# Scores in four 64x64 tiles with two masked key copies, and a preparation in another order with means by products with ones

## What was changed

Scores: the two halves of the partitions now hold tokens of their own (two gathers of 64 partitions), the masks select one of two key tokens and one of four query rows, and each of 8 blocks is four 64x64 products. Preparation: the key and value means are taken by eight products with ones on TensorE rather than by two pair sums on GpSimd and four products; the mode maps go through F rather than T; units use other PSUM tensors and another order; five low parts of units are copied by ScalarE rather than three; the low part of one query weight goes from GpSimd to VectorE; and orders on all engines change.

```diff
-BANKS = [0, 1, 2, 3, 1, 3, 2, 3]
+BANKS = [0, 1, 0, 1, 3, 0, 3, 2]
-BY_POOL = [0, 1, 4]
-TURNED = [3, 4, 5]
-OPEN = 3
+BY_POOL = [0, 1]
+TURNED = [1, 2, 3, 4, 5]
+OPEN = 2
...
-    c[p, C_MQ + p % 16 // 4] = 1
-    c[p, C_MK + p % 4] = 1
+    c[p, C_MQ + p % 8 // 2] = 1
+    c[p, C_MK + p % 2] = 1
...
-        KB = sb("KB", [P, B, S, D])
+        KB = sb("KB", [P, B, 2, D])
...
-                    sp.dma_start(qkc[:, :, :, :].rearrange("p i b d -> p i (b d)"),
-                                 scratch[w].rearrange("i g (rs b) d -> (g rs) i (b d)", b=B)).then_inc(s["qk_in"], 16)
+                    for h in range(2):
+                        sp.dma_start(qkc[64 * h:64 * h + 64, :, :, :].rearrange("p i b d -> p i (b d)"),
+                                     scratch[w].rearrange("i g (x h b) d -> h (g x) i (b d)", h=2, b=B)[h]).then_inc(s["qk_in"], 16)
...
-                    pool.wait_ge(wkv_in, 16)
-                    for i, pair in enumerate(kv_pairs):
-                        link0(g.tensor_tensor(pair, wsum[:, 4 * i:4 * i + 2, GD:], wsum[:, 4 * i + 2:4 * i + 4, GD:], ALU.add))
-                    pool.sem_inc(kv_summed, 1)
...
-                    for q in range(S):
+                    for q in range(2):
                         m = a_.activation(KB[:, :, q, :], qkc[:, 1, :, :], ACT.Copy, scale=mask_k[:, q:q + 1])
...
+                def scores_of(b):
+                    for r in range(0, R, 2):
+                        for h in range(2):
+                            half_ = slice(64 * h, 64 * h + 64)
+                            m = mm(T[32 * r:32 * r + 64, 512 * h + 64 * b:512 * h + 64 * b + 64],
+                                   QA[half_, b, r:r + 2, :].rearrange("p r d -> p (r d)"),
+                                   KB[half_, b, :, :].rearrange("p s e -> p (s e)"), start=True, stop=True, skip_group_check=True)
+                    return m
...
                     for b in range(B):
-                        m = mm(T[:, P * b:P * b + P], QA[:, b, :, :].rearrange("p r d -> p (r d)"),
-                               KB[:, b, :, :].rearrange("p s e -> p (s e)"), start=True, stop=True)
+                        m = scores_of(b)
                     m.then_inc(s["s_done"], 1)
...
-                    for i in range(4):
-                        m = mm(HT[:, 0:512], ones[:, :], kv_pairs[i // 2][:, i % 2, :], start=(i == 0), stop=(i == 3), skip_group_check=True)
-                    m.then_inc(mean_done, 1)
+                    for k in ks:
+                        m = mm(HT[:, 0:512], ones[:, :], wsum[:, k, GD:], start=(k == 0), stop=(k == K - 1), skip_group_check=True)
+                    if K - 1 in ks:
+                        m.then_inc(mean_done, 1)
...
                     expert(0)
                     expert(1)
-                    expert(2)
                     mean()
-                    for n in range(3):
-                        less_mean(n)
-                    whole(3)
+                    kv_mean(range(0, 4))
+                    less_mean(0)
+                    less_mean(1)
                     low_powers()
-                    kv_mean()
-                    less_high(3)
-                    whole(4)
+                    less_high(1)
+                    kv_mean(range(4, K))
                     high_powers()
                     turned_powers()
-                    less_high(4)
-                    q_mean()
+                    whole(2)
+                    whole(3)
+                    less_high(2)
+                    q_mean(range(0, 6))
+                    less_high(3)
+                    q_mean(range(6, K))
...
                     keys(1)
+                    h_high(2, 0)
                     h_by_token(2, htok[0])
+                    exponential(1)
                     values(1)
-                    exponential(1)
```

More of the change, by code:

```diff
@@ L157, in tower @@
         mask_q = cst[:, C_MQ:C_MQ + R]
-        mask_k = cst[:, C_MK:C_MK + S]
+        mask_k = cst[:, C_MK:C_MK + 2]
         with ExitStack() as early:
@@ L170, in tower @@
             mrow = sb("mrow", [N, L], F32R, early)
-            kv_pair = sb("kv_pair", [P, L], F32, early)
+            sb("gap__", [P, L], F32, early)
             arg, turns = sb("arg", [P, HEAD, Z_ALL], F32, early), sb("turns", [P, HEAD, Z_ALL], F32, early)
@@ L185, in tower @@
             c2w = sb("c2w", [P, K, 2, N], F32R, under_keys)
-        KB = sb("KB", [P, B, S, D])
+        KB = sb("KB", [P, B, 2, D])
+        sb("keys_rest", [P, B * 2 * D])
         pm, pt = sb("pm", [P, R, K, C]), sb("pt", [P, R, K, C])
@@ L221, in tower @@
                    for i in range(2)]
-        cls_scratch = nc.dram_tensor("cls_scratch", (2, G, 16, D), F32, kind="Internal").ap()
+        cls_scratch = nc.dram_tensor("cls_scratch", (2, G, 8, D), F32, kind="Internal").ap()
         GD = G * D
@@ L250, in part_of @@
             return wsum[:, ks, at], wh[:, ks, at], wl[:, ks, at], mean.unsqueeze(1).to_broadcast([P, many, at.stop - at.start])
-        kv_pairs = [t.rearrange("p (k n) -> p k n", k=2) for t in (ksum[:, 1, :], kv_pair[:, :])]
         const_in, a_in, b_in, cls_in, small_in, maps_in, wkv_in = (
@@ L265, in tower @@
             sem(n) for n in ("gated", "lora_summed", "lora_shift", "lora_scaled", "ones_ready", "neg_ready", "opened"))
-        ksum_ready, kv_summed, wq_summed, bias_summed, small_ready = (
-            sem(n) for n in ("ksum_ready", "kv_summed", "wq_summed", "bias_summed", "small_ready"))
+        ksum_ready, wq_summed, bias_summed, small_ready = (
+            sem(n) for n in ("ksum_ready", "wq_summed", "bias_summed", "small_ready"))
         mean_done, mean_hi, mean_lo = sem("mean_done"), sem("mean_hi"), sem("mean_lo")
+        clst_in = sem("clst_in")
         unit_rest, unit_lo_copied, negid_ready = sem("unit_rest"), sem("unit_lo_copied"), sem("negid_ready")
@@ L279, in tower @@
                  c_ready hi2_done lo2_done otok_read var2_ready h2b_ready f0_done f1_done y0_done y_ready
-                 y_out filled cls_var cls_biased cls_split cls_added cls_ready cls_spread cls_product cls_moved cls_rows cls_out f2_done y2_done dve_passed sp_passed dve_chain act_chain pool_chain""".split()
+                 y_out filled cls_var cls_biased cls_split cls_added cls_ready cls_spread cls_product cls_moved cls_rows cls_out f2_done y2_done dve_passed sp_passed pe_passed dve_chain act_chain pool_chain""".split()
         s = {n: sem(n) for n in names}
@@ L346, in turn_qk @@
                     if later(n, 2):
-                        wait("qk_in", 16 * (n - 1))
+                        wait("qk_in", 2 * 16 * (n - 1))
                     sp.dma_start(scratch[w].rearrange("i g t d -> t (i g) d"),
@@ L360, in turn_cls @@
                     sp.dma_start(cls_scratch.rearrange("i g t d -> t (i g) d"),
-                                 qk[0:16, :].rearrange("p (i d) -> p i d", d=D)).then_inc(s["qk_written"], 16)
+                                 qk[0:8, :].rearrange("p (i d) -> p i d", d=D)).then_inc(s["qk_written"], 16)
                     wait("qk_written", 16)
-                    sp.dma_start(qkc[:, :, 0, :], cls_scratch.rearrange("i g t d -> (g t) i d")).then_inc(s["qk_in"], 16)
+                    sp.dma_start(qkc[0:64, :, 0, :], cls_scratch.rearrange("i g t d -> (g t) i d")).then_inc(s["qk_in"], 16)
+                    sp.dma_start(qkc[64:128, :, 0, :], cls_scratch.rearrange("i g t d -> (g t) i d")).then_inc(s["qk_in"], 16)
                 def store(n):
@@ L386, in weights @@
                     sp.dma_start(part[:, :, :], maps).then_inc(maps_in, 16)
+                    sp.dma_start(clst[:, :], cls.rearrange("(a k) -> a k", k=K)).then_inc(clst_in, 16)
                     for k in range(RING):
@@ L551, in queries @@
                 def queries(n):
-                    pool.wait_ge(s["qk_in"], 16 * (n + 1))
+                    pool.wait_ge(s["qk_in"], 2 * 16 * (n + 1))
                     if later(n):
@@ L559, in cls_queries @@
                 def cls_queries():
-                    pool.wait_ge(s["qk_in"], 16)
+                    pool.wait_ge(s["qk_in"], 2 * 16)
                     g.tensor_tensor(QA[:, 0, :, :], qkc[:, 0, 0, :].unsqueeze(1).to_broadcast([P, R, D]),
@@ L589, in start @@
                     first_powers()
+                    pool.wait_ge(s["powers_ready"], 1)
                     for n in BY_POOL:
                         part_low(n)
+                    pool.wait_ge(part_lo, len(PARTS) - len(BY_POOL))
                     query_bias()
+                    scale_first(0, cls_var1, cls_rs1)
                     term(2)
-                    scale_first(0, cls_var1, cls_rs1)
                     powers_first(2)
@@ L651, in h_transposed, with h_whole, h_high @@
                     a_.activation(hh[w][:, :, :], hw[w][:, :, :], ACT.Copy).then_inc(s["hi_done"], 1)
+                def h_whole(n, w):
+                    act.wait_ge(s["tok_done"], n)
+                    a_.activation(hw[w][:, :, :].rearrange("p k (r c) -> p r k c", r=R),
```

(165 more changed lines are left out.)

5 lines of the change are left out of this document (1 added, 4 removed).

## What the kernel has to compute

```python
h = _L0_tok_ref(A_abslog, A_phase, x, 1024)          # rows by powers of complex modes
h = concatenate([broadcast(cls_tok), h], axis=1)
h = h + attn(layernorm(h)); h = h + ffn(layernorm(h))

def attn(x):                                         # D = 32, 32 heads, 8 key/value heads
    q, k, v = x @ Wq + bq, x @ Wk + bk, x @ Wv + bv  # [b, s, D, heads]
    k, v = repeat(k, 4, axis=-1), repeat(v, 4, axis=-1)
    scores = einsum('bsdh,bseh->bsde', q, k) / sqrt(D)
    return einsum('bsde,bseh->bsdh', softmax(scores), v).reshape(..., EMB)

def ffn(x):                                          # 16 experts of rank 16, folded into W
    return x @ W.T + bias + sum_e(w[e] * (x @ A[e].T) @ Bf[e].T)
```

## Where the time went without the edit

| what | value |
|---|---|
| median of 3 runs | 521.97 us (521.87 to 522.34) |
| the profiled execution | 523.93 us |
| its span on the core | 522.1 us |
| TensorE busy | 499.4 us (96%) |
| VectorE busy | 403.3 us (77%) |
| ScalarE busy | 220.5 us (42%) |
| GpSimd busy | 250.0 us (48%) |

### Its profile

The page is one execution under the profiler, slowest core; times in us unless marked ns, Lnnn a source line. Parts: engine busy times, 40 slices in busy tenths (PEclk is TensorE's granted clock), DMA queues, the critical chain, the costliest instruction groups (busy, mean ns, idle before and its releaser), DMA issues.

```text
span 522.1 us, 11361 instructions
## 1 busy us (share of the span) xinstructions
PE 499.4 (96%) x4599; PEld 457.9 (88%) x4599; DVE 403.3 (77%) x513; ACT 220.5 (42%) x294; POOL 250.0 (48%) x196
## 2 busy tenths in 40 slices
PE   4989889889999999999999999999999999999997
PEld 2435487879999999999999999999999999999997
DVE  6999974698878786768886776777777879796684
ACT  5356634625251646261615552525252525243520
POOL 0138960416775737386757283616171525250324
PEclk9989989999999999999999999999999999999999
DMA  8983002020303030303030302121212121212111
GB/s 341 405 312 100 11 4 49 5 41 22 72 15 78 14 79 12 83 10 83 10 81 12 69 24 63 32 62 33 62 31 62 31 55 35 51 30 49 34 41 52
DMA packets 50397, 34.68 MB, mean 66 GB/s; under 512 B 35984, under 2 KB 44560, under 8 KB 49840
## 3 DMA queue, kind: packets, MB, share of 16 engines
q1 hardware_dynamic: 50064, 33.79, 22.9%
q10 hardware_dynamic: 288, 0.26, 0.2%
HBM read 21.30 MB, written 12.75 MB: 65 GB/s over the span
## 4 chain that ended last, share of the span: by engine, by line
PE 84%; DVE 10%; DMA 2%; issue 2%; ACT 2%; DVEq 0%; SPq 0%; ACTq 0%
PE F L907 30%; PE Q L907 26%; PE T L925 6%; PE T L971 5%; PE HT L934 3%; PE F L1061 2%; PE Q L1030 1%; PE F L1007 1%; PE HT L1061 1%; DVE pm L1277 1%; PE F L1018 1%; PE T L1061 1%; PE T L1020 1%; DMA lora_a<-in_fa 1%; DVE pm L1253 1%
## 5 line engine op out<-in xcount | busy, mean ns | idle before, releaser
L907 PE MATMUL F<-fh,hh 128*128 128x256 f32 x504 | 104.3, 287 | 0.0
L907 PE MATMUL F<-fl,hh 128*128 128x256 f32 x504 | 101.6, 282 | 0.0
L907 PE MATMUL Q<-wh,hh 128*128 128x256 f32 x384 | 89.0, 297 | 0.0
L556 POOL TENSOR_TENSOR QA<-qkc,cst 128x1024 f32<-128x1024 f32 x16 | 34.8, 2173 | 103.8 <-DMA qkc<-qk_scratch 90.6
L907 PE MATMUL Q<-wl,hh 128*128 128x256 f32 x384 | 83.1, 282 | 0.0
L907 PEld LDWEIGHTS F<-fh,hh 128*128 128x128 f32 x504 | 77.7, 189 | 1.6
L907 PEld LDWEIGHTS F<-fl,hh 128*128 128x128 f32 x504 | 77.8, 189 | 0.0
L713 ACT ACTIVATE hh<-hw 128x512 fp32r<-128x512 f32 x32 | 20.2, 632 | 115.9 <-DVE hw L1375 114.5
L907 PE MATMUL F<-fh,hl 128*128 128x256 f32 x504 | 67.7, 287 | 0.0
L907 PEld LDWEIGHTS Q<-wh,hh 128*128 128x128 f32 x384 | 63.4, 189 | 1.1
L907 PEld LDWEIGHTS F<-fh,hl 128*128 128x128 f32 x504 | 63.2, 189 | 0.7
(11 more groups left out here) (250 smaller groups left out, 920.2 us busy)
## 6 DMA issues: line engine op xcount, KB each, us to landing
out_rows<-E SPq DMA_DIRECT2D x60, 128.0 KB, 2.1
stage<-in_wt SPq DMA_DIRECT2D x4, 1024.0 KB, 12.1
ring<-in_wq SPq DMA_DIRECT2D x8, 512.0 KB, 12.2
qk_scratch<-qk SPq DMA_DIRECT2D x16, 256.0 KB, 3.0
qkc<-qk_scratch SPq DMA_DIRECT2D x16, 256.0 KB, 2.6
wsum<-in_wkv SPq DMA_DIRECT2D x1, 2048.0 KB, 19.8
xc<-in_x SPq DMA_DIRECT2D x32, 64.0 KB, 2.3
lora_a<-in_fa SPq DMA_DIRECT2D x1, 1024.0 KB, 5.2
```

What stands on the lines that cost most here:

```text
L556: g.tensor_tensor(QA[:, :, :, :], qkc[:, 0, :, :].unsqueeze(2).to_broadcast([P, B, R, D]), mask_q.unsqueeze(1).unsqueeze(3).to_broadcast([ ...
L907: m = mm(dst[:, at:at + 256], take(t, k), a[:, k, cols.start + at:cols.start + at + 256], start=(n == 0 and at == 0), stop=(n == 3 * K - 1 ...
```

## Timing with the edit

Run time went down by 1.5%.

The changed kernel takes 514.99 us (median of 4 runs, 512.47 to 515.27), the kernel before 522.15 us beside it. The ratio is 0.9851 with a 95% interval of 0.9827 to 0.9876: 7.2 us less. The profiled execution took 515.21 us and its span is 513.4 us.

The account below looks back on a forecast made before the run. TensorE was taken to bound the kernel, busy in every slice from about 130 us on. From 522 us, 11 us for the scores and 3 us for the preparation were taken off: 508 us, range 499 to 517.

Parts of the forecast that it names:

- Both terms of the sum: Scores in 16 groups, 11 us less, and the preparation before the steady part, 3 us less.
- that second term: Preparation, a chain over all engines: shorter by 3 us in all, as later units move back by as much TensorE work.
- Scores, a term that was mis-sized: TensorE's scores in each group: 64 half-products in four quarters, about 1.0 us instead of 1.71, 11 us over 16 groups.
- Key copies and gather "give nothing": Second masked key copy and split gather, off TensorE: they stay behind TensorE's work and give nothing.
- what I had said of its inside: Preparation: mean products add 3.5 us, largely in TensorE's waits; group 1's exponential avoids four value copies, some 2 to 3 us.
- The other side: Scores: quarters don't run side by side, 53 ns each, 1.7 us more per group, 546 us; chance of slower 0.09.
- The middle case: Scores: weight loads hold quarters at 27 ns each, scores as long as before, near 519 us; no chance of its own.

## Looking back

### Why the time fell by 7 us and not by 14

I forecast 508 us and a range of 499 to 517; the kernel takes 514.99. The direction and the mechanism of the scores held. Both terms of the sum were too large: the scores gave about 8.5 us where I had put 11, and of the preparation's 3 us nothing was left in the whole change. That the time lies in the range all the same is owed to the range's width, not to that second term.

**The cause of the gain** is the scores in four 64x64 quarters that run side by side. With this part alone (its two key copies and split gather included), on the kernel before, the time is 513.18 us against 522.18; with the same products ordered so that neighbours share a quarter, it is 551.42 us (one execution). A group's scores take 1.18 us of TensorE instead of 1.71, and TensorE is busy throughout a step (28.00 of the 28 us from 150 to 178 us, before and after), so 0.53 us come off each of 16 groups, 8.5 us.

**Scores, a term that was mis-sized.** I estimated 14 to 18 ns for a record, rounded this to 1.0 us for a group, and took off 0.7 us, 11 us in all. A record takes 17 ns, 1.09 us for 64, and entering the scores costs 0.09 us that I had left out. Measured are 0.53 us for a group, which makes 8.5 us in all. The step between two groups confirms it: from group 3 to group 16 the change is 6.99 us shorter, 0.54 a group.

The Trainium skill, "TensorEngine Tiling (Array Packing)", Key Properties, says that different tiles can load weights and multiply in parallel; the trace agrees, with 17 ns from one record to the next against 52 when neighbours share a quarter. The same list says that a change of the tiling mode drains TensorE; the 0.09 us at the entry fits that, but no run here separates it from other costs of the entry.

**Key copies and gather "give nothing".** Nearly so. Two key copies on ScalarE instead of four (1.03 us instead of 2.12) shortened one wait, before the scores of group 1, from 1.41 to 0.35 us; from group 3 on they lie behind TensorE's work. The gather, the load of queries and keys from DRAM, did not stay behind that work everywhere. Split in two it landed 4.5 us after its first issue at group 2, against 2.6 us for a whole one, and TensorE waited there for the queries masked from it. It is not the main cause of that wait: with the new preparation and a whole gather TensorE still waits 1.41 us instead of 2.09. Its share, at most the 0.7 us between them, no run separates.

**Preparation, the step that failed.** I counted 3 us. The new preparation alone is worth 1.4 us (520.79 against 522.18), and in the whole change nothing of it is left: the scores of group 3 begin at 145.59 us before, at 142.66 with the scores' part alone, and at 144.38 with the whole change, and the whole change takes 514.99 us where the scores' part alone takes 513.18. Much of what I had said of its inside did come. Of the eight products for key and value means (7.2 us, against 3.5 for four before) the first four run while the mean goes through ScalarE and VectorE, where TensorE had stood idle for 2.4 us. The exponential of group 1, now ahead of the value copies, starts 4.5 us earlier (98.50 against 103.00). TensorE was 3.1 us ahead when it began the output of group 1 (2.7 with the new preparation alone).

What I hadn't looked at is VectorE's order at the end of the preparation. The change moves the variances of group 2 behind the transposed weights of group 1 and the class row, and puts the attention of group 1 ahead of the queries and keys of group 2. These lay finished for 5.8 us before VectorE took them up, against 3.6 us in the kernel before; from there to the masked queries it took 10.6 us more, and TensorE waited 2.09 us. Behind the wait it ran at the lower granted clock for about 3.6 us. With only these two places of VectorE's order turned back, the kernel takes 511.27 us, 3.7 us less.

**The sum.** The two parts alone bring 9.0 and 1.4 us, 10.4 together, and the whole change only 7.2: the missing 3 us are the wait and its clock. With VectorE's order turned back in those two places the kernel is 10.9 us faster than before, about the sum of the parts. How much of the 3.7 us is the wait and how much the clock isn't separated by a run, but the rows allow an estimate. The wait is 2.09 us. From the start of these scores to the sixth pair of products behind them TensorE needs 3.87 us (116.93 to 120.80), and 2.39 us with the two places turned back (115.19 to 117.58), so the clock takes about 1.5 us. Of the change's four executions three had a mean granted clock of 0.996 to 0.997 and took 514.8 to 515.3 us; one had 1.000 and took 512.47 us.

**The other side.** The way to 546 us, quarters that don't run side by side, was real: this is what the order by quarters does, with 551.42 us. The order of the products in the program kept the change from it. The middle case, 27 ns a record and scores as long as before, did not come: a record takes 17 ns.

### What to carry to other kernels

Read the rate of small tiled products from the distance between neighbours in the timeline, never from the mean of a record: 223 and 225 ns stood for 52 and 17 ns. Place products on different quarters next to each other in the program, since the same ones grouped by quarter cost twice what the full-size products took (3.33 against 1.71 us a group).

When a preparation is reordered, follow the lead to the first step of the steady part, engine by engine: an in-order engine that puts a product's evacuation behind two other pieces of work cost this kernel its whole lead, and the lower clock after the wait took some more.

### What was unexpected of the hardware

In the changed kernel a wait of 2.09 us of TensorE was followed by about 3.6 us at the lower granted clock (scores at 1.63 us instead of 1.09, then pairs of products at 0.63 us instead of 0.40). In the kernel with the new preparation alone, a wait of 1.41 us at the same place was followed by 0.40 us a pair and a mean granted clock of 1.00. The kernel before, in its preparation, has waits of 2.36 and 1.82 us that were followed by the lower clock (granted 0.52 from 31 to 33 us, and 0.50 from 68.7 to 72.0 us) and one of 1.60 us that was not. The new preparation has no such stretch before the scores of group 2; what that alone is worth no run shows.

The times of the two parts don't add up: 9.0 and 1.4 us alone, 7.2 us together, and with VectorE's order mended 10.9. The wait that the preparation brings is 1.41 us alone. In the whole change TensorE comes to it 0.4 us sooner and the masked queries come 0.2 us later, so the wait is 2.09 us, and only there does the lower clock follow.
